# Top-2 experts: a tile's statistics moved on VectorE, the next tile's logits moved on TensorE

## The edit

In VectorE's turn, the three instructions of `stats` (of tile i-1) move from in front of the maximum of the logits, the normalization and the exponentials' maximum to behind that maximum (`dve.max`), where they stand together. In TensorE's turn, the logits of tile i+1 move from between expert pairs 0 and 1 to behind pair 1. No instruction is added or removed except a wait on VectorE's own counter.

```diff
@@ VectorE
                     part_of_rstd(i, 0)
-                    if norms:
-                        counted = stats(i, 0)
                     if gates:
                         dve.wait_ge(s_lgsb, i + 2)
                         dve.tensor_reduce(neg[:, :], lg[:, :], AX_X, ALU.max, negate=True).then_inc(s_neg, 1)
...
                     part_of_rstd(i, 1)
-                    if norms:
-                        step.after(counted)
-                        counted = stats(i, 1)
                     if gates:
 
                         dve.wait_ge(s_ex, i + 2)
...
                         step(dve.max(top[:, :], ex[:, :]))
                         picked = step.n
                     if norms:
+                        counted = stats(i, 0)
+                        step.after(counted)
+                        counted = stats(i, 1)
                         step.after(counted)
                         stats(i, 2)
@@ TensorE
+                    if tiled(i):
+                        experts(i, par, 1)
                     if tiled(i + 1):
                         pe.wait_ge(s_xlo, i + 2)
...
                         split_products(ps[:, 1, 0:E], lambda l, c: xs[q][:, l, c, :],
                                        lambda r, c: gws[:, r, c, :]).then_inc(s_lg, 1)
                     if tiled(i):
-                        experts(i, par, 1)
                         pe.wait_ge(s_wt, i + 1)
```

## What the kernel has to compute

```python
def _L0_ffn_ref(x, gate_w, gate_b, expert_w, expert_b):
    gates = jax.nn.softmax(jnp.einsum('bsh,eh->bse', x, gate_w) + gate_b, axis=-1)
    top_gates, top_idx = jax.lax.top_k(gates, TOP_K)
    expert_out = jnp.einsum('bsh,eoh->bseo', x, expert_w) + expert_b
    selected = jnp.take_along_axis(expert_out, top_idx[..., None], axis=2)
    return (selected * top_gates[..., None]).sum(axis=2)
...
x = x + jnp.tanh(g_ffn[0]) * _L0_ffn_ref(_layernorm(x, axis=-1), ...)
x = x + jnp.tanh(g_xattn[1]) * _L1_xattn_ref(_layernorm(x, axis=-1), ...)
```

## The kernel as it stood

| | |
|---|---|
| time, median of 3 runs | 1414.37 us (1410.46 to 1418.31) |
| profiled execution | 1411.63 us, span 1409.8 us |
| TensorE (PE) busy | 1310.0 us, 93% of the span |
| VectorE (DVE) busy | 1101.0 us, 78% |
| ScalarE (ACT) busy | 691.4 us, 49% |
| GpSimd (POOL) busy | 413.2 us, 29% |
| mean granted TensorE clock | 0.976 |
| expert matmuls (L1775, 512 columns) | 672, first at 286.1, last at 801.8 us |

### Profiler output for the unedited kernel

One profiled execution on the slowest core, in us unless ns is written; L12 is line 12 of the kernel. 1 busy time (PEld: TensorE's weight loads), 2 busy tenths in 40 slices (PEclk: granted clock), 3 DMA queues, 4 the chain that ended last, 5 costly groups with the idle time before them and its releaser, 6 DMA issues. The chain is left out here.

```text
span 1409.8 us, 36465 instructions
## 1 busy us (share of the span) xinstructions
PE 1310.0 (93%) x11864; PEld 969.2 (69%) x11864; DVE 1101.0 (78%) x3711; ACT 691.4 (49%) x1639; POOL 413.2 (29%) x580
## 2 busy tenths in 40 slices
PE   5899999899989999999799989999988998998998
PEld 3777878644557777776544568878867887885666
DVE  7788778678789998889678777676765886668997
ACT  2566767543445555555333356766752323332321
POOL 2333336434443344446134423432420000000000
PEclk8999999999999999999889999999999999999999
DMA  5544455231233333334011233333347351550000
GB/s 162 138 138 124 124 142 168 83 113 45 80 107 99 92 85 90 94 88 127 16 53 46 81 106 107 88 92 103 87 131 205 123 171 50 142 144 22 16 15 23
DMA packets 134073, 138.11 MB, mean 98 GB/s; under 512 B 38601, under 2 KB 121292, under 8 KB 133836
## 3 DMA queue, kind: packets, MB, share of 16 engines
q1 hardware_dynamic: 133948, 136.51, 33.8%
HBM read 100.98 MB, written 35.48 MB: 97 GB/s over the span
## 5 line engine op out<-in xcount | busy, mean ns | idle before, releaser
L1143 DVE TENSOR_REDUCE negm<-ps 112x1 f32<-112x375 f32 x512 | 260.5, 542 | 106.9 <-PE ps L1267 104.9
L1267 PE MATMUL ps<-kst,qst 96*112 96x375 f16 x768 | 230.8, 335 | 15.1 <-DVE negm L1143 7.1
L853 ACT ACTIVATE p<-ps 125x448 f32<-125x448 f32 x336 | 177.1, 542 | 106.8 <-PE ps L1295 70.7
L1282 PE MATMUL ps<-qst,kst 112*125 112x224 f16 (+1 forms) x1152 | 209.1, 263 | 8.4 <-POOL qst L822 4.3
L822 POOL TENSOR_TENSOR qst<-m_row,diag 16x448 f16<-16x448 f16 x128 | 130.0, 1043 | 281.6 <-ACT m_row L932 276.6
L1282 PEld LDWEIGHTS ps<-qst,kst 112*125 112x125 f16 (+1 forms) x1152 | 145.9, 137 | 43.1 <-issue 9.0
L1775 PE MATMUL ps<-fw,xs_e 128*128 128x512 f16 x672 | 165.8, 385 | 0.0
L1127 DVE TENSOR_SCALAR ps<-ps 125x448 f32<-125x448 f32 x192 | 120.1, 629 | 30.3 <-PE ps L1282 30.3
L1139 DVE CUSTOM_DVE_ANT_0 with_mask<-ps,mask_add 112x375 f16<-112x375 f32 x256 | 134.2, 545 | 9.5 <-issue 8.0
L1267 PEld LDWEIGHTS ps<-kst,qst 96*112 96x112 f16 x768 | 96.4, 130 | 47.8 <-DVE negm L1143 20.5
L1190 PE MATMUL ps<-wkv_split,ctxT 128*125 128x256 f16 x864 | 120.2, 276 | 0.4 <-DVE ks L1098 0.4
(11 more groups left out here) (262 smaller groups left out, 2500.7 us busy)
## 6 DMA issues: line engine op xcount, KB each, us to landing
k_split<-ks SPq DMA_DIRECT2D x48, 375.0 KB, 3.5
kst<-k_split SPq DMA_DIRECT2D x96, 187.5 KB, 2.9
fw<-in_w SPq DMA_DIRECT2D x16, 1024.0 KB, 7.3
qst<-q_split SPq DMA_DIRECT2D x96, 112.0 KB, 2.4
kst<-k_split SPq DMA_DIRECT2D x96, 93.8 KB, 2.7
stage<-in_ctxT SPq DMA_DIRECT2D x16, 375.0 KB, 3.8
ctxn<-in_ctx SPq DMA_DIRECT2D x16, 375.0 KB
rows<-x SPq DMA_DIRECT2D x48, 112.9 KB, 2.7
```

The lines of the kernel that those rows point to most:

```text
L853: act.activation(p[p_of[hg]][kt], ps[0:KR, BK_ST + n % 2, 0:4 * S], ACT.Exp).then_inc(s_exp, 1)
L1143: dve.tensor_reduce(g.negm[1 - par][:, h:h + 1], scored, AX_X, ALU.max, negate=True).then_inc(s_max, 1)
L1267: mm = pe.matmul(ps[0:S, BK_S + h % 2, 0:SK], g.q_stack[q][0:96, h, :], g.k_stack[q][0:96, h // 2, :], start=True, stop=True)
L1282: mm = pe.matmul(bank[:, 2 * r * S:2 * (r + 1) * S], g.k_stack[par][0:rows, pr, kt * KR:(kt + 1) * KR], g.q_stack[par][0:rows, 2 * pr:2 * ...
```

## Timing with the edit

The kernel needs nearly the same time, 0.3% less.

The changed kernel takes 1408.99 us (median of 20 runs, 1404.37 to 1411.41) where the kernel before takes 1412.74 us (20 runs, 1409.4 to 1418.31): a ratio of 0.997, with a 95% interval of 0.996 to 0.9979, so the gain is small but clear of the noise. By the medians it is 3.75 us, or 0.3%. The busy time did not fall (TensorE 1309.7 us for 1310.0, VectorE 1105.5 for 1101.0): what went is waiting.

What follows compares the result with a forecast made beforehand. VectorE was taken to set the pace in a layer's middle, and TensorE at 6.09 us a tile after the change. A gain of 22 x 0.25 = 5.5 us gave 1409 us, range 1403 to 1415 us.

Steps and rivals of the forecast that it cites:

- The pace of the middle: Middle of an expert layer: distance between tiles' first pairs falls from 6.34 to TensorE's 6.09 us, VectorE no longer setting it.
- The wait as the cause: VectorE ahead of the statistics: idle 0.81 us until GpSimd's addition, the logits' maximum queued behind; some 0.3 us lost again.
- VectorE's own turn, about 5.9 us: VectorE's turn in a layer's middle: shorter by about 0.5 us, to 5.9 us, below TensorE's 6.09.
- Where TensorE stood: TensorE behind pair 0: its quarter of a microsecond a tile is waiting for VectorE's low half before the logits.
- The move of the logits as a help: Logits behind pair 1: takes the low half's wait off TensorE and gives the gate weights the logits' time.
- The first turn's late logits: Each layer's first turn: the second tile's logits come one pair, about 1.3 us, later, costing under 1 us in all.
- The count of tiles: Tiles whose wait shows: some 11 of 14 in each of two layers, 22 x 0.25 = 5.5 us gained.
- The way to the other side: VectorE: the statistics' chain, exposed behind the maximum, costs more than the filled idle time, say 0.25 us a tile; about 1420 us.

## Looking back

### Why the prediction was right, and which term was off

The cause of the gain is one wait. In each turn of the loop VectorE stood idle, for 0.81 us in the turn that was read, until GpSimd's last addition of a tile arrived, with the next tile's gates queued behind; with that wait alone taken out of the way, and no other order changed, the kernel took 1406.41 us beside 1412.02, while the whole change took 1409.65. The forecast said that the pace of the layer's middle hangs on that wait, and that it passes to TensorE once the wait is filled.

- **The pace of the middle: right.** Forecast was 6.09 us a tile, the distance of an early tile without waits. The changed kernel has 6.09 us in all six middle distances of both layers (from the transposes of turn 4 to those of turn 10), 36.54 us for 38.64 and 38.30 before.
- **The wait as the cause: right, and shown.** With the wait alone taken away, and the order of both engines as before, the kernel took 1406.41 us beside 1412.02, and the middle was 36.54 us.
- **VectorE's own turn, about 5.9 us: it fits.** In the changed kernel VectorE waits 0.2 us a turn for work that TensorE paces, which leaves about 5.9 of the 6.09 (an estimate).
- **Where TensorE stood: read in part.** The forecast put TensorE's quarter of a microsecond a tile down to the low half, ahead of the logits. Behind a first pair at 293.95, in a turn without waits, and behind one at 319.99, in the turn that was read, stand these logits and transposes of the gate weights:

```profile
295.25 0.30 PE L1775 MATMUL ps<-gws_e,xs_e 128*128 128x8 f16 x6
...
296.69 0.27 PE L1818 MATMUL ps<-ident,weight_e 128*8 128x128 f32 x1
...
321.39 0.30 PE L1775 MATMUL ps<-gws_e,xs_e 128*128 128x8 f16 x6
...
322.98 0.27 PE L1818 MATMUL ps<-ident,weight_e 128*8 128x128 f32 x1
```

  The logits come 1.40 us for 1.30 behind the pair, the transpose 2.99 for 2.74: 0.10 us went to the low half and 0.15 to the gate weights. VectorE makes both, so the forecast of the pace did not suffer.
- **The move of the logits as a help: wrong.** The forecast credited it with hiding the wait for the low half and with giving the gate weights time. With the logits moved alone the kernel took 1413.04 us beside 1412.02 and the middle stayed at 38.68 and 38.34 us; with the statistics moved alone it took 1408.91 us, as with both. Once VectorE is early, TensorE's old order has nothing to hide.
- **The first turn's late logits, "under 1 us in all": nothing speaks against it.** With the logits moved alone both layers together are 0.12 us longer behind the first turn; inside it no cost can be told.
- **The count of tiles: the mis-sized term.** The forecast took 0.25 us on 22 tiles, 5.5 us. The traces show 0.32 us on the 12 of the two middles (2.10 + 1.76 = 3.86 us), and 3.11 us over both layers. The other turns gave 0.37 us in the first layer and took back 1.12 us in the second.
- **The way to the other side, a chain that costs more than the idle time it fills: a loss came in some turns, mostly for another reason.** In turns 1, 2, 10 and 11, outside the loop, VectorE also takes Newton steps for reciprocal roots, and one of them already sat out GpSimd's addition, so that there was no idle time to fill. There the move made the stretch from the biased logits to expert 4's addition 2.62 us for 2.05 (second layer, turn 2). Of these 0.57 us, 0.43 are the normalization, which took 0.94 us for 0.51 beside GpSimd's next addition, where the statistics had run unhindered at 0.42; the rest goes with the new order. With the statistics in front again in the turns with Newton steps, that stretch was 2.06 us and the second layer 1.41 us shorter by its trace. The forecast missed that such turns differ: it read one turn of the loop and took it for all.

That the time itself, 1408.99 us, is the forecast 1409 is luck. The gain is 3.75 us, a third less than the 5.5 of the forecast sum, and the two meet only because the kernel before, run more often, was 1412.74 us and not 1414.37.

### What to carry to other kernels

When an engine that runs in order waits in the middle of its turn for another engine, put independent work that another engine waits for in front of that wait, and look first whether the next engine's own unhindered pace (here 6.09 us, read from an early turn) caps the gain. Read every kind of turn, not only the loop's: the turns before and behind the loop carried other work that had already filled the wait, and there the move only put another instruction beside GpSimd's next addition. A small instruction that takes several times its usual time is a wait, too, though the profile counts it as busy. Test the halves of a two-part change apart; here one half gave everything: 1408.91 us with the statistics moved alone, 1409.65 with both, 1413.04 with the logits moved alone.

### What the runs showed of the hardware

A VectorE instruction can be held for the whole of a GpSimd instruction, and the profile then counts it as busy, not as waiting. The Newton step on 128 x 4 elements took 0.16 us at 723.45 us and 0.72 us at 725.52 us, where GpSimd's addition ran from 725.50 for 0.73 us; both end within 0.02 us of each other. In the kernel before, the same step took 0.72 us at 727.11, beside an addition from 727.09 for 0.73 us. So "idle before" missed a wait for GpSimd of about 0.55 us in that turn.

The normalization of 128 x 256, which reads one such tile, looks held in the same way: 0.94 us at 726.24 and 0.51 us at 728.25, each ending 0.15 or 0.16 us behind a GpSimd addition, and 0.40 us at 289.10 in the changed kernel. The statistics (`BATCH_NORM_STATS2` of 128 x 256) took 0.42 us at 727.86 beside such an addition (727.89, 0.72 us) and were not held.

The Trainium skill, page "SBUF — State Buffer", section "SBUF: two separate sides", says that VectorE and GpSimd share one pair of ports as an exclusive lock that is held for a whole instruction, and that a VectorE instruction with two SBUF inputs contends for it with a GpSimd instruction that reads SBUF. The trace agrees: the Newton step, with two inputs, took 0.72 us for 0.16.
